# A fused attention, feed-forward and expert kernel: the dense part's steps written out, with scatters, norms, maxima and the output layer reordered

## The chip, the cores and the metric

The kernel runs on one core of one Trainium2 chip. The metric is the device time of one execution in microseconds (us).

## What is computed

Eight sequences of 256 tokens with 512 features pass through four residual layers, each behind a layer norm that has no weights.

```
x = x + xattn(layernorm(x), ctx)      # 32 heads of 16, 8 key/value groups, padding mask, softmax over keys
x = x + ffn(layernorm(x))             # ternary weights: silu(x w1) * (x w3), then w2; 1365 hidden units
x = x + channels(layernorm(x), ctx)   # softmax over a 512x512 matrix of channel scores, times ctx
x = x + experts(layernorm(x))         # router, top 4 of 32 experts, hidden 192
```

The norms ahead of layers 2, 3 and 4 are called LN2, LN3 and LN4 in the code.

## The kernel before

The program has a dense part (layers 1 to 3, the router and the scatter of rows to the experts' lists) and an expert part of 95 blocks of 128 rows. The change touches the dense part alone. Each engine (PE, DVE, ACT, POOL, and SP for transfers) runs its own list of instructions in the order in which the code writes it; semaphores are the only tie between them. An instruction that waits holds up all that stands behind it on its engine.

The dense part is a software pipeline over the eight sequences. One **step** b works on four of them at once:

- `back` (sequence b): feed-forward layer, LN3, channel layer, LN4, router and slots.
- `c` = b + 1: the attention scores' first pass ("scores A", in 32 units, only for the row maxima, reduced on DVE in L1063), the maxima's split into three float16 parts, the second pass ("scores B", in 16 units, exponentials on ACT), the product with the values, the output layer `wo`, and LN2.
- `d` = b + 2: norm 1 transposed, keys, values and queries.
- `e` = b + 3: loads, norm 1 (`front_norm`), and the context's high half (`context_high`).

The steps run from b = -1 to 7. On every engine steps -1 and 0 are written out, steps 1 to 4 are one hardware loop (`Fori` in `all_steps`), and steps 5 to 7 are written out again.

Within a step PE's order is: feed-forward up products in six pairs of hidden tiles (`hp` 0 to 5), with one unit of scores A after each product (L880, L773); the down product with the other units (L896); the transpose of the maxima (L780); the front of `d` (norm 1 transposed, keys, values, queries, L723); channel scores (L843) between units of scores B (L792, L795), value products (L829) and channel products (L853, L860); the transpose of LN4's rows and the router; the attention's transposes (L976, L732); the output layer; and the transpose of LN2's rows. Two marks are used below. **F** is the start of a step's first up product and **M** is the transpose of the maxima, after its last down product.

Float32 values go to PE as float16 high and low halves. ACT makes the high half, and DVE or POOL subtracts it to make the low one. POOL makes the low halves of the gated hidden units (`g_lo`, L508; DVE may not write `g32` of pair hp before `g_lo` of pair hp - 2), of the context (`ctx16`, L503) and of the rows (L492), raises variances to the power -1/2 for every norm (`rstd`, L447), adds a bias (L452), issues the eight indirect scatters of the last sequence's rows (L485), and converts eight chunks of expert weights a step (`split_chunk`, L468 to L474). ACT issues a chunk's store and the next load (`exchange_chunk`). A chunk's split waits for its load.

A norm of two token tiles is `add_and_norm`: for each tile an add, `bn_stats`, `bn_aggr`, the variance, a wait for POOL's `rstd`, and the scaling (L1011), one tile after the other.

The maxima go from DVE (`split_maxima`, L1074 to L1078) through DRAM to `q_stack` on SP's queue (`stack_maxima`, L378 and L381). Scores B wait for them.

## Time and profile before

| | us |
|---|---|
| median of 3 runs | 1568.2 (1566.56 to 1572.15) |
| the profiled execution | 1573.42 |
| its span, first to last instruction | 1571.7 |
| first F (step 0) | 182.97 |
| last F (step 7) | 1015.76 |
| PE busy | 1178.9 (75%) |
| DVE busy | 893.7 (57%) |
| POOL busy | 761.3 (48%) |
| ACT busy | 461.1 (29%) |

The profiled execution is one run of the program. A busy share is the share of the span in which an engine executed something. The expert part takes from about 1123 us to the end.

### The profile page before, as it was taken

The numbers are of one execution on the slowest core, as the hardware profiler recorded it, in microseconds if no ns is written. First come the engines' busy times: TensorE is split into PE (matmuls) and PEld (weight loads), VectorE is DVE, ScalarE is ACT, GpSimd is POOL, SyncE is SP. The second block draws the span as 40 slices with busy tenths as digits, with TensorE's granted clock in tenths as the row PEclk, the third lists the DMA queues.
The fourth block names the chain that finished last, engine by engine and source line by source line (L and its number), as shares of the span: only waits on it lengthen the run. The fifth ranks groups of instructions, "written<-read, shape, count | busy, mean of one in ns | idle before, by whom it ended". The sixth has DMA issues, their size and how long they took to land. (4 is left out here: it accounts for less than half of the span.)

```text
span 1571.7 us, 26680 instructions
## 1 busy us (share of the span) xinstructions
PE 1178.9 (75%) x7838; PEld 687.6 (44%) x7839; DVE 893.7 (57%) x3185; ACT 461.1 (29%) x813; POOL 761.3 (48%) x939
## 2 busy tenths in 40 slices
PE   0348799779599699689789797674098899999980
PEld 0214463453364364365365363341055455555550
DVE  8652585765675575675676574525244455545542
ACT  5004226116116115214314314312032333333330
POOL 2510275474574484575575484486323434544440
PEclk9958899889899799899889898887599999999995
DMA  8160624834844853753753852445699999877769
GB/s 320 51 127 20 164 97 135 247 121 131 222 156 133 203 174 103 185 201 107 179 195 111 203 182 84 154 156 196 234 382 353 278 301 229 151 136 128 133 106 327
DMA packets 137191, 279.64 MB, mean 178 GB/s; under 512 B 15117, under 2 KB 50645, under 8 KB 136602
## 3 DMA queue, kind: packets, MB, share of 16 engines
q1 hardware_dynamic: 73738, 120.97, 26.3%
q10 hardware_dynamic: 44304, 115.09, 22.0%
q0 software_dynamic: 19072, 42.68, 13.7%
q8 instruction: 32, 0.52, 0.1%
q14 instruction: 45, 0.37, 0.1%
HBM read 174.75 MB, written 117.32 MB: 186 GB/s over the span
## 5 line engine op out<-in xcount | busy, mean ns | idle before, releaser
L1656 PE MATMUL bank<-ring,xT 128*128 x1140 | 219.2, 329 | 17.7 <-issue 15.1
L1063 DVE CUSTOM_DVE_ANT_0 probs<-bank,mask_q 128x256 f16<-128x256 f32 x512 | 189.2, 419 | 43.6 <-issue 41.2
L474 POOL TENSOR_TENSOR w_out<-w_raw,w_out 128x512 f16<-128x512 f32 (+1 forms) x192 | 190.1, 1017 | 5.2
L1577 POOL DMA_INDIRECT acc_dram<-y,index x95 | 148.4, 1562 | 30.7 <-issue 21.8
L773 PE MATMUL bank<-k_stack,q_stack 65*128 65x256 f16 x512 | 112.5, 306 | 63.6 <-DVE row_max L1063 41.7
L1656 PEld LDWEIGHTS bank<-ring,xT 128*128 128x128 f16 x1140 | 107.7, 98 | 101.5 <-issue 59.2
L567 ACT ACTIVATE probs<-bank 128x1024 f32<-128x1024 f32 x128 | 127.8, 1024 | 74.3 <-PE bank L795 74.1
L1576 POOL TENSOR_TENSOR last_nothing<-ones 1x1 f16<-1x1 f16 x95 | 19.0, 200 | 212.7 <-ACT y L1608 114.9
L1687 PE MATMUL bank<-ring,hT 128*128 x475 | 118.4, 380 | 0.5 <-DVE hT L1820 0.5
L880 PE MATMUL bank<-xT,w1t 128*128 128x256 f16 x704 | 109.3, 309 | 10.1 <-ACT xT L603 6.2
L792 PE MATMUL bank<-mask_k,ident 128*128 128x512 f16 x256 | 101.1, 395 | 6.9 <-ACT probs L567 4.9
L880 PE MATMUL bank<-xT,w3t 128*128 128x256 f16 x704 | 105.1, 301 | 0.0
L795 PE MATMUL bank<-q_stack,k_stack 68*128 68x512 f16 x256 | 100.4, 392 | 0.0
L773 PEld LDWEIGHTS bank<-k_stack,q_stack 65*128 65x128 f16 x512 | 47.3, 105 | 112.2 <-DVE row_max L1063 73.7
L470 POOL CAST w_out<-w_raw 128x512 f16<-128x512 f32 (+1 forms) x192 | 96.2, 532 | 0.0
L1820 DVE COPY hT<-bank 128x384 f16<-128x384 f16 x95 | 34.0, 358 | 104.7 <-PE bank L1677 103.7
L447 POOL TENSOR_TENSOR rstd<-var_eps,neg_half 128x1 f32<-128x1 f32 x48 | 26.7, 556 | 134.9 <-DVE var_eps L1008 134.8
L627 ACT ACTIVATE shared<-bank,half_s 128x512 f32<-128x512 f32 (+1 forms) x48 | 31.3, 652 | 204.2 <-PE bank L880 204.2
L880 PEld LDWEIGHTS bank<-xT,w1t 128*128 128x128 f16 x704 | 75.9, 110 | 31.6 <-ACT xT L603 5.7
L896 PE MATMUL bank<-w2t,shared 128*128 128x512 f16 x352 | 89.6, 381 | 0.0
L1608 ACT ACTIVATE y<-bank,gain 128x512 f32<-128x512 f32 x95 | 65.3, 687 | 73.7 <-DMA acc_dram<-y,index 42.6
L732 PE MATMUL bank<-ident,xn 128*128 128x128 f32 x192 | 34.1, 316 | 66.2 <-DVE xn L1011 47.1
(239 smaller groups left out, 2243.6 us busy)
## 6 DMA issues: line engine op xcount, KB each, us to landing
w_dram<-w_out ACTq DMA_DIRECT2D x66, 640.0 KB
ring<-w_dram SPq DMA_DIRECT2D x32, 1280.0 KB, 10.9
x_rows<-xs_dram ACTq DMA_DIRECT2D x95, 264.0 KB, 4.5
w_raw<-gu ACTq DMA_DIRECT2D x64, 384.0 KB, 5.2
xs_dram<-zeros_dram SPq DMA_DIRECT2D x8, 1056.0 KB, 15.0
q_stack<-q_dram SPq DMA_DIRECT2D x32, 256.0 KB, 8.3
w_raw<-da ACTq DMA_DIRECT2D x32, 256.0 KB, 6.0
w_raw<-db ACTq DMA_DIRECT2D x64, 128.0 KB
```

The lines of the kernel that those rows point to most:

```text
L470: ins = pool.tensor_copy(dst, src)
L474: ins = pool.tensor_tensor(dst, src, high, ALU.subtract)
L567: act.activation(probs[:, u % PROBS], bank[:, 2 * (u % 2):2 * (u % 2) + 2, :].rearrange("p a n -> p (a n)"), ACT.Exp, scale=1.0 / 4.0).the ...
L773: last = pe.matmul(bank[:, 6 + u % 2, r * SEQ:(r + 1) * SEQ], q_stack[0:ROWS_A, h, qt * P:(qt + 1) * P], k_stack[0:ROWS_A, g, :], start=Tr ...
L792: pe.matmul(out.rearrange("p (a n) -> p a n", a=2), ident16[:], mask_k[:, kt, :].unsqueeze(1).to_broadcast([P, 2, SEQ]), start=True, stop= ...
L795: last = pe.matmul(out, k_stack[0:ROWS_B, g, kt * P:(kt + 1) * P], q_stack[0:ROWS_B, h:h + 2, :].rearrange("k h q -> k (h q)"), start=Fals ...
L880: last = pe.matmul(bank[:, 2 * (hp % 2) + which, a * SEQ:(a + 1) * SEQ], w[:, ft, h0:h0 + P], xT16[:, part, ft, :], start=(ft == 0 and par ...
L896: last = pe.matmul(bank[:, 4 + tt, :], g16[:, part, ht, tt * P:(tt + 1) * P], w2t[:, ht, :], start=(ht == 0 and part == HI), stop=(ht == H ...
L1063: last = dve.tensor_tensor_reduce(out=biased_scores[:, 2 * (u % 2) + r], in0=bank[:, 6 + u % 2, r * SEQ:(r + 1) * SEQ], in1=mask_q[:, qt, ...
L1577: pool.indirect_dma_start(out=acc_dram[u % 2], out_offset=bass.IndirectOffsetOnAxis(ap=index[:, u], axis=0), in_=y32[:, u % XBUFS, :], in_ ...
L1656: last = pe.matmul(bank[:, 2 + u % 2, 0:GU], xT[:, u % XBUFS, lp, ft, :], columns(slot, ft // 2, rp, ft % 2 * GU, GU), start=(ft == 0 and ...
L1687: last = pe.matmul(bank[:, 6 + u % 2, :], hT[:, u % 2, left_, :], columns(slot, half, part, 2 * GU, DM), start=(j == 0), stop=(j == len(pr ...
```

## The change

- **Steps.** `all_steps` writes out all nine steps on every engine; the hardware loop goes. SP's waits take constants.
- **Scatters.** POOL issues four scatters ahead of `g_lo` of pair 0 and four behind it. Chunk 0's split and the context's low half, which stood ahead of pair 0, move behind pairs 1 and 2, chunks 1 and 2 to pairs 3 and 4, chunk 3 behind LN3's rows. DVE's cast of the context moves from the head of the step to pair 2. ACT, not SP, waits for the scatters' landing, and exchanges chunk 4 ahead of LN3's rows.
- **Norm 3 and the maxima.** DVE begins LN3 ahead of the maxima's split and weaves the two, together with the low half of `d`'s front.
- **Norms.** All three add the second tile before or while the first waits for `rstd`.
- **Rows in place.** Norm 1 is written over `xin`; the next load of `x` so waits for PE's transposes of it. `front_norm` and `context_high` move from behind the output layer to ahead of LN4, and POOL's part of them too.
- **Router.** The expert membership (`members`) and `token` move behind the attention's scaling.
- **Output layer.** PE computes all three passes of token tile 0, then those of tile 1, and waits for halves of its operand; the up product too starts on the first half.

```diff
-    SPLIT_AT = {4: (1,), 5: (2, 3)}
-
-    EXCHANGE_AT = {0: 1, 2: 2, 5: 3}
+    SPLIT_AT = {1: 0, 3: 1, 4: 2}
+
+    EXCHANGE_AT = {0: 1, 3: 2, 5: 3}
...
-    def all_steps(eng, step):
-
-
-
-        for b in (-1, 0):
+    def all_steps(step):
+
+
+
+        for b in range(-1, BATCH):
             step(b)
-        with eng.Fori(1, BATCH - 3) as b:
-            step(b)
-        for b in range(BATCH - 3, BATCH):
-            step(b)
...
-            value = sp.snap(value)
-            sp.wait_ge(s["started"], 1)
-            sp.wait_ge(semaphore, value)
+            if value > 0:
+                sp.wait_ge(semaphore, value)
...
-        def load_next(e):
-
-            sp_wait(s["xf_ready"], 2 * e)
+        def load_rows(e):
+
+
+            sp_wait(s["f_transposed"], 2 * e)
             sp.dma_start(xin[:], pick(x_d, e).rearrange("(t p) d -> p t d", p=P)).then_inc(s["x_loaded"], 16)
+
+        def load_context(e):
...
-                load_next(e)
+                load_context(e)
             if c_too:
...
-            if back and not (isinstance(b, int) and b == 0):
-                sp_wait(s["xn_stored"], b * TT * TOPK * 16)
-                sp.sem_inc(s["rows_free"], 1)
+            if e_too:
+                load_rows(e)
...
-        def scatter_rows(b):
-
-            pool.wait_ge(s["slots_ready"], b + 1)
-            pool.wait_ge(s["rows_lo"], b * 4 + 4)
-            pool.tensor_tensor(pool_nothing[:, 0:1], ones16[0:1, 0:1], ones16[0:1, 0:1], ALU.add)
-            for tt in range(TT):
+        def scatter_rows(b, tt):
+
+            if tt == 0:
+                pool.wait_ge(s["slots_ready"], b + 1)
+                pool.wait_ge(s["rows_lo"], b * 4 + 4)
+                pool.tensor_tensor(pool_nothing[:, 0:1], ones16[0:1, 0:1], ones16[0:1, 0:1], ALU.add)
+            if True:
...
-                pool.wait_ge(s["ctx_hi"], b + 1)
-                pool.tensor_tensor(ctx16[:, LO], ctx_raw[:], ctx16[:, HI], ALU.subtract).then_inc(s["ctx_lo"], 1)
-                split_chunk(b, 0)
+                if b > 0:
+                    scatter_rows(b - 1, 0)
...
-                    if hp == 0 and not (isinstance(b, int) and b == 0):
-                        scatter_rows(b - 1)
-                    if hp == 2 and c_too:
-                        add_bias(b + 1)
-                    for k in SPLIT_AT.get(hp, ()):
-                        split_chunk(b, k)
+                    if hp == 0 and b > 0:
+                        scatter_rows(b - 1, 1)
+                    if hp in SPLIT_AT:
+                        split_chunk(b, SPLIT_AT[hp])
+                    if hp == 2:
+                        if c_too:
+                            add_bias(b + 1)
+                        pool.wait_ge(s["ctx_hi"], b + 1)
+                        pool.tensor_tensor(ctx16[:, LO], ctx_raw[:], ctx16[:, HI],
+                                           ALU.subtract).then_inc(s["ctx_lo"], 1)
                 inverse_deviation(b, LN3)
                 rows_low(b, LN3)
+                split_chunk(b, 3)
...
-                inverse_deviation(b, LN4)
-                rows_low(b, LN4)
-                split_chunk(b, 5)
-                split_chunk(b, 6)
             elif c_too:
                 add_bias(b + 1)
             if e_too:
                 deviations("f_stats", "f_rstd", var_epsf, rstdf, (b + 3) * TT)
                 context_low(b + 3)
+            if back:
+                inverse_deviation(b, LN4)
+                rows_low(b, LN4)
+                split_chunk(b, 5)
+                split_chunk(b, 6)
...
+                exchange_chunk(b, 4)
+                if b > 0:
+
+                    act.wait_ge(s["xn_stored"], b * TT * TOPK * 16)
                 rows_high(LN3, 0)
...
-                pe.wait_ge(s["hi_ready"], c * 6 + 2)
-                for passes in ((0, 1), (2,)):
-                    if passes == (2,):
-                        pe.wait_ge(s["lo_ready"], c * 6 + 2)
-                    for tt in range(TT):
-                        last = three(bank[:, tt, :], lambda p, i: xT16[:, p, i, tt * P:(tt + 1) * P],
-                                     lambda p, i: wo16[:, p, i, :], FT, passes, LEFT_LOW_LAST)
-                        if passes == (2,):
-                            last.then_inc(s["wo_ready"], 1)
+                for tt in range(TT):
+                    for j, (lp, rp) in enumerate(LEFT_LOW_LAST):
+                        for ft in range(FT):
+                            if ft % 2 == 0 and j != 1:
+                                pe.wait_ge(s[("hi_ready", "lo_ready")[lp]], c * 6 + 1 + ft // 2)
+                            last = pe.matmul(bank[:, tt, :], xT16[:, lp, ft, tt * P:(tt + 1) * P], wo16[:, rp, ft, :],
+                                             start=(j == 0 and ft == 0), stop=(j == 2 and ft == FT - 1))
+                    last.then_inc(s["wo_ready"], 1)
...
-                for tt in range(TT):
-                    steps.then(add(tt))
-                    normalise(xn, res, tt, stats, moments, var_eps, rstd, "stats_ready", "rstd_ready",
-                              batch * 3 * TT + ln * TT + tt, steps).then_inc(s["xn_ready"], 1)
+                first = batch * 3 * TT + ln * TT
+
+                def moments_of(tt):
+                    steps.then(dve.bn_stats(stats[:, tt], res[:, tt]), alone=True)
+                    steps.then(dve.bn_aggr(moments[:, tt], stats[:, tt]))
+                    dve.tensor_scalar(var_eps[:, tt:tt + 1], moments[:, tt, 1:2], EPS, None,
+                                      ALU.add).then_inc(s["stats_ready"], 1)
+
+                def apply(tt):
+                    dve.wait_ge(s["rstd_ready"], first + tt + 1)
+                    dve.tensor_scalar(xn[:, tt], res[:, tt], moments[:, tt, 0:1], rstd[:, tt:tt + 1],
+                                      ALU.subtract, ALU.mult).then_inc(s["xn_ready"], 1)
+
+                steps.then(add(0))
+                moments_of(0)
+                if waiting:
+                    waiting[0]()
+                else:
+                    steps.then(add(1))
+                apply(0)
+                if waiting:
+                    waiting[1]()
+                    steps.then(add(1))
+                moments_of(1)
+                if waiting:
+                    waiting[2]()
+                apply(1)
...
+            maxima = Chain(dve, s["m_step"], 3, c)
+
+            def first_maxima():
+                if c_too:
+                    split_maxima(c, maxima, 0)
+
+            def front():
+                if d_too:
+                    front_low(d)
+
+            def last_maxima():
+                if c_too:
+                    split_maxima(c, maxima, 1)
+
+            if back:
+
+                add_and_norm(b, LN3, add_ffn, (first_maxima, front, last_maxima))
+            else:
+                first_maxima()
+                front()
+                last_maxima()
...
+            if e_too:
+                front_norm(e)
+
+                dve.wait_ge(s["ctxT_saved"], d * 16 + 16)
+                context_high(e)
+            if back:
...
+                if back:
+                    members()
+                low_part(c, T_ATTN_OUT, 6)
+                if back:
+                    token()
                 if d_too:
                     place_values(d)
-                low_part(c, T_ATTN_OUT, 6)
-                if e_too:
-                    front_norm(e)
-
-                    dve.wait_ge(s["ctxT_saved"], d * 16 + 16)
-                    context_high(e)
                 dve.wait_ge(s["biased"], c + 1)
```

DVE, in step 0, around LN3 (before). `m` and `m_rest` are the maxima's parts, `xTf` the low half of `d`'s front.

```order
L1074 TENSOR_SCALAR m<-bank 64x128
L1075 SCALAR_TENSOR_TENSOR m_rest<-bank,m 64x128
L1077 CAST m<-m_rest 64x128
L1078 TENSOR_TENSOR m<-m_rest,m 64x128
L1042 TENSOR_TENSOR xTf<-bank,xTf 128x512 x2
L1105 SCALAR_TENSOR_TENSOR res<-bank,ffn_scale,res 128x512
L1006 BN_STATS stats<-res 128x6
L305 MEMSET nothing 1x1
L1007 BN_AGGR moments<-stats 128x2
L1008 TENSOR_SCALAR var_eps<-moments 128x1
L1011 TENSOR_SCALAR xn<-res,moments,rstd 128x512
```

DVE, the same place now. Ahead of these rows stand LN3's first add and its moments.

```order
L1074 TENSOR_SCALAR m<-bank 64x128
L1075 SCALAR_TENSOR_TENSOR m_rest<-bank,m 64x128
L1100 TENSOR_SCALAR xn<-res,moments,rstd 128x512
L1042 TENSOR_TENSOR xTf<-bank,xTf 128x512 x2
L1129 SCALAR_TENSOR_TENSOR res<-bank,ffn_scale,res 128x512
L1093 BN_STATS stats<-res 128x6
L303 MEMSET nothing 1x1
L1094 BN_AGGR moments<-stats 128x2
L1095 TENSOR_SCALAR var_eps<-moments 128x1
L1078 CAST m<-m_rest 64x128
L1079 TENSOR_TENSOR m<-m_rest,m 64x128
L1100 TENSOR_SCALAR xn<-res,moments,rstd 128x512
```

The first half of the split now stands between LN3's first moments and its first scaling, the second half between the second moments and the second scaling.

DVE, in step 0, from the router's last result to the attention's scaling (before); `inv_sum` is the softmax's inverse sum.

```order
L1195 CAST top_e<-idx 128x8
L1198 TENSOR_TENSOR shared<-top_e,expert_f 128x256
L1201 TENSOR_REDUCE member<-shared 128x64
L1203 TENSOR_SCALAR token_f<-token_f 128x2
L1212 RECIPROCAL inv_sum<-bank 128x16
L1216 TENSOR_TENSOR xn<-bank,inv_sum 128x4x4x16
L1212 RECIPROCAL inv_sum<-bank 128x16
```

DVE, the same place now:

```order
L1241 CAST top_e<-idx 128x8
L1268 RECIPROCAL inv_sum<-bank 128x16
L1272 TENSOR_TENSOR xn<-bank,inv_sum 128x4x4x16
L1268 RECIPROCAL inv_sum<-bank 128x16
L1272 TENSOR_TENSOR xn<-bank,inv_sum 128x4x4x16
L1268 RECIPROCAL inv_sum<-bank 128x16
L1272 TENSOR_TENSOR xn<-bank,inv_sum 128x4x4x16
L1268 RECIPROCAL inv_sum<-bank 128x16
L1272 TENSOR_TENSOR xn<-bank,inv_sum 128x4x4x16
L1248 TENSOR_TENSOR shared<-top_e,expert_f 128x256
L1251 TENSOR_REDUCE member<-shared 128x64
L1122 TENSOR_TENSOR xT<-bank,xT 128x512 x2
```

The two membership rows and `token_f` no longer stand ahead of the four pairs of attention rows.

POOL, in step 6, from the context's low half to pair 2's low half (before); `shared<-shared` is `g_lo`.

```order
L503 TENSOR_TENSOR ctx<-ctx_raw,ctx 128x1024
L468 TENSOR_TENSOR pool_nothing<-ones 1x1
L470 CAST w_out<-w_raw 128x4x128
L470 CAST w_out<-w_raw 128x4x64
L470 CAST w_out<-w_raw 128x512
L474 TENSOR_TENSOR w_out<-w_raw,w_out 128x4x128
L474 TENSOR_TENSOR w_out<-w_raw,w_out 128x4x64
L474 TENSOR_TENSOR w_out<-w_raw,w_out 128x512
L508 TENSOR_TENSOR shared<-shared 128x512
L481 TENSOR_TENSOR pool_nothing<-ones 1x1
L485 DMA xs_dram<-xs_row,slot_u 69632x528 x8
L508 TENSOR_TENSOR shared<-shared 128x512 x2
```

POOL, the same place now:

```order
L477 TENSOR_TENSOR pool_nothing<-ones 1x1
L481 DMA xs_dram<-xs_row,slot_u 69632x528 x4
L503 TENSOR_TENSOR shared<-shared 128x512
L481 DMA xs_dram<-xs_row,slot_u 69632x528 x4
L503 TENSOR_TENSOR shared<-shared 128x512
L463 TENSOR_TENSOR pool_nothing<-ones 1x1
L465 CAST w_out<-w_raw 128x4x128
L465 CAST w_out<-w_raw 128x4x64
L465 CAST w_out<-w_raw 128x512
L469 TENSOR_TENSOR w_out<-w_raw,w_out 128x4x128
L469 TENSOR_TENSOR w_out<-w_raw,w_out 128x4x64
L469 TENSOR_TENSOR w_out<-w_raw,w_out 128x512
```

The scatters now begin the step in two groups of four, and chunk 0 follows pair 1.

## Rows read from the trace of the kernel before

**Rows 1.** Windows from F to M of steps 0 to 6: bounds, length, busy times.

```profile
182.97:223.21 40.24, 39.33 (x284) 28.27 (x285) 32.32 (x175) 6.90 (x12) 25.16 (x32) 0.94 0.59 205
294.23:344.83 50.60, 41.38 (x284) 29.37 (x285) 35.35 (x182) 7.02 (x12) 35.12 (x41) 0.87 0.58 208
417.13:467.98 50.85, 42.70 (x285) 30.17 (x286) 35.77 (x182) 6.96 (x12) 36.17 (x44) 0.87 0.59 205
540.18:589.77 49.59, 42.67 (x285) 29.85 (x286) 33.89 (x182) 7.01 (x12) 33.77 (x42) 0.87 0.60 211
663.03:711.96 48.93, 41.60 (x285) 29.44 (x286) 33.76 (x182) 7.01 (x12) 33.69 (x41) 0.90 0.61 214
782.75:829.77 47.02, 42.42 (x284) 29.91 (x285) 36.03 (x182) 6.96 (x12) 35.98 (x44) 0.86 0.57 200
898.93:943.84 44.91, 41.41 (x284) 29.39 (x285) 35.74 (x182) 7.01 (x12) 37.38 (x47) 0.90 0.56 196
```

**Rows 2.** DVE's context cast, L1119: what ended its engine's idle time, us, times.

```profile
  issue: 17.8, 3
```

**Rows 3.** Timeline of DVE, step 5, pair 3: start, us, line, idle before.

```profile
808.78 0.69 DVE L1136 SCALAR_TENSOR_TENSOR shared<-shared,bank 128x512 f32<-128x512 f32 x1 [4.11 <-POOL shared L508]
```

**Rows 4.** POOL's groups by line, steps 1 to 6: busy us, mean ns, idle before.

```profile
L474 POOL TENSOR_TENSOR w_out<-w_raw,w_out 128x512 f16<-128x512 f32 x147 | 145.9, 1019 | 4.0
L470 POOL CAST w_out<-w_raw 128x512 f16<-128x512 f32 x145 | 72.7, 533 | 0.0
L485 POOL DMA_INDIRECT xs_dram<-xs_row,slot_u x48 | 46.8, 975 | 13.8 <-issue 13.8
L508 POOL TENSOR_TENSOR shared<-shared 128x512 f16<-128x512 f32 (+1 forms) x36 | 38.4, 1077 | 24.3 <-ACT shared L633 24.2
...
L452 POOL TENSOR_TENSOR xres<-xres,bo_row 128x1024 f32<-128x1024 f32 x6 | 14.1, 2346 | 0.0
L503 POOL TENSOR_TENSOR ctx<-ctx_raw,ctx 128x1024 f16<-128x1024 f32 x6 | 12.8, 2126 | 26.9 <-DVE ctx L1119 26.9
```

**Rows 5.** Timelines of POOL and DVE at the start of step 6.

```profile
898.55 0.19 POOL L468 TENSOR_TENSOR pool_nothing<-ones 1x1 f16<-1x1 f16 x1 [2.20 <-DMA w_raw<-db]
...
902.75 0.55 DVE L1248 CAST slot_u<-slot_f 128x8 uint32<-128x8 f32 x1
```

**Rows 6.** Timelines of PE and SP behind M of step 5.

```profile
841.39 1.89 PE L843 MATMUL bank<-xs_row,ctx 128*128 128x512 f16 x8 [2.18 <-ACT xs_row L608]
...
832.63 0.64 SPq L378 DMA_DIRECT2D m_dram<-m  x1
834.80 0.64 SPq L381 DMA_DIRECT2D q_stack<-m_dram  x2
```

**Rows 7.** Timelines of PE and DVE around the attention's scaling, step 5.

```profile
882.71 1.28 PE L732 MATMUL bank<-ident,xn 128*128 128x128 f32 x8 [2.61 <-DVE xn L1216]
...
877.72 1.27 DVE L1198 TENSOR_TENSOR shared<-top_e,expert_f 128x256 f32<-128x256 f32 x1
...
880.70 0.26 DVE L1212 RECIPROCAL inv_sum<-bank 128x16 f32<-128x16 f32 x1
```

**Rows 8.** Timelines of PE and DVE, output layer and LN2, step 5.

```profile
884.94 6.73 PE L723 MATMUL bank<-wo,xT 128*128 128x512 f16 x24 [0.95 <-ACT xT L603]
896.99 1.12 PE L732 MATMUL bank<-ident,xn 128*128 128x128 f32 x4 [2.30 <-DVE xn L1011]
...
890.94 0.69 DVE L1115 TENSOR_TENSOR res<-bank,xres 128x512 f32<-128x512 f32 x1 [5.22 <-PE bank L723]
```

**Rows 9.** Timeline of DVE: LN4's first add in step 5; norm 1 and context cast, step 4.

```profile
860.03 0.69 DVE L1110 SCALAR_TENSOR_TENSOR res<-bank,res 128x512 f32<-128x512 f32 x1 [6.47 <-PE bank L860]
...
769.37 0.68 DVE L1006 BATCH_NORM_STATS2 statsf<-xin 128x6 f32<-128x512 f32 x1
...
773.82 0.69 DVE L1003 CAST ctxT<-ctxT_raw 128x1024 f16<-128x1024 f32 x1
```

**Rows 10.** Timeline of DVE in step 7, LN3's first scaling.

```profile
1059.69 0.55 DVE L1011 TENSOR_SCALAR xn<-res,moments,rstd 128x512 f32<-128x512 f32 x1 [6.52 <-POOL rstd L447]
```

91 lines of the change are left out of this document (44 added, 47 removed).

## The prediction

> **What bounds the kernel now.** I read the profile by stage, because the busy shares of the whole run mix stages with different limits. Nothing in the expert part changes, so all of the answer lies between the first step and step 7. There PE is the engine that works most, but it does not work all the time; the question is where it waits, and on whom.
>
> The windows from F to M [rows 1] are the first view. The same PE work (284 or 285 matmuls each time) takes 40.24 us in step 0 and 50.60, 50.85, 49.59, 48.93, 47.02 and 44.91 us in steps 1 to 6, 291.90 us together. The reader is to see two things in these rows. PE's busy time hardly grows, so the rest is waiting. And step 0, which is the only one without scatters, is the only one near 40. Steps 2, 3 and 4, which are entered over the loop's edge, are among the longest; straight code follows in 5 and 6.
>
> Two causes show. At the loop's edge DVE's first instruction, the context cast, sat idle three times for 17.8 us in all, with "issue" as its releaser [rows 2]: no engine and no transfer kept it, so it is the jump itself. And in step 5 DVE waited 4.11 us before it could write pair 3's hidden units, for POOL's low half of pair 1 [rows 3]; POOL was issuing its eight scatters then. Here POOL is the bound of a stage in which its own busy share looks harmless.
>
> Behind M the timelines of step 5 show shorter waits: 2.18 us of PE for ACT's cast of LN3's rows [rows 6], 2.61 us for DVE's attention rows [rows 7], 0.95 us for ACT ahead of the output layer, and after it DVE's norm of two tiles in series, with PE idle 2.30 us before the second transpose [rows 8].
>
> **The change, part by part. F to M.** The loop's edges and the pair-3 stall both fall in this stage, so I price them together, by the work that is left on POOL. POOL's chain of a step starts when the slots are ready, at 903.30, which is F + 4.4 [rows 5]. It then holds eight scatters at (46.8 + 13.8) / 48 = 1.26 us, 10.1; six low halves at 1.08, 6.5; three chunks instead of the former three and one at the head, each 145.9 / 48 + 72.7 / 48 = 4.55 us, 13.7; the bias, 2.35; the context, 2.13 [rows 4]. That makes 34.8 us, and about 1 us for the first pair's high half, which ACT cannot deliver before the second pair starts: the last low half is out at F + 40.2. Behind it PE has one tile of down products, 12 matmuls and a unit of scores A, which at 6.73 / 24 = 0.28 us each is 3.4 [rows 8]. So M is at F + 43.6, if the chain starts on time. It may not: the chunk ahead of the scatters waited 2.20 us for its load and only began at 898.55 [rows 5], and F now comes earlier against that load; that adds up to 2.7. From below, the stage can't beat step 0's 40.2. Bounds for a stage are 41 and 46.3; I take 44.0, nearer to the chain's sum than to step 0, since the chain is made of measured pieces. Six stages then take 264.0 and the term is 291.9 - 264.0 = **27.9** (bounds 45.9 and 14.1). The pair-3 stall goes: four scatters and pair 0 are 6 us, so pair 1's low half is out near F + 19, while DVE wants it near F + 22. The bound moves from the middle of the up products to the tail of the down products. If this cover fails, DVE's unit reductions stop behind the waiting write, and PE with them.
>
> **LN3 and the maxima.** In step 5 M is 829.77. The maxima's split is out at 832.6, stored and reloaded in two hops of which the first takes 834.80 - 832.63 = 2.2 us [rows 6]; scores B start when PE ends the channel scores, 843.3 or M + 13.5. Now LN3's scaled rows are 4 us earlier, so PE's 2.18 us wait goes: it could start scores B at M + 11.3. But the split's second half stands behind the front's low half and the second tile's moments, 3.5 us later, at M + 6.2 to 6.8, and two hops of 2.2 and an issue of 0.6 behind that come to M + 11.2 to 11.8. These two small transfers also meet others now, the load of x and chunk 4's exchange, which stood elsewhere. What is queued behind the wait is all of scores B and, behind the exponentials, the whole rest of the step. The gain is between 2.2 and a loss of 1; I take 1.0 for each of steps 0 to 4 and 2.0 for steps 5 and 6, which load no x: 5 x 1.0 + 2 x 2.0 = **9.0**.
>
> **Norm 1 ahead of LN4.** It takes 769.37 to 774.51, 5.1 us [rows 9], and the place it moves to holds 6.47 us of idle DVE [rows 9]. But POOL must serve it after its last channel half, and then makes the context's low half while LN4 asks for its first `rstd`; I work this out as 1.3 us late, less 0.7 that the woven norm gives back. PE reaches LN4's transpose just when the rows are ready today, so there is no slack: a cost of 0.6 in steps 0 to 4, **-3.0**. Nothing is gained where it leaves, as DVE waited for PE there anyway.
>
> **Router.** The membership and token rows fill DVE from 877.72 to 880.70, though PE's transposes were ready [rows 7]. Behind the attention rows they are hidden by ACT's cast. PE's 2.61 us wait [rows 7] shrinks to about 0.3: 2.3 in steps 0 to 6, **16.1**. The membership's own user, the positions, waits behind the output layer and has time.
>
> **Output layer and LN2.** Starting on the first half of the operand gives 0.5 of the 0.95 [rows 8]. LN2's first add came 6.0 us after the layer's start, and the second tile was scaled at 12.0 [rows 8], 3.0 for each tile. Tile 0 is now done half-way, near 3.6 to 4.1; tile 1 still at 6.7. Add 0.7, the first scaling 0.5 and the second tile's 2.4 behind that: 10.3, a gain of 1.7. The up product on its first half gives 0.5 more. That is 2.7 in steps -1 to 6, 8 x 2.7 = **21.6**.
>
> **Step 7.** DVE waited 6.52 us for `rstd` behind POOL's chunks [rows 10]. One chunk fewer stands ahead of it, 4.55, so I take **4.0**.
>
> **The rest.** Loop registers and SP's constants lie beside longer waits and cost nothing; the scatters' landing is long past when ACT asks for it. The first load of x into `xin` now waits for PE's transposes, some 3 us, in front of a 98 us start that waits for other transfers.
>
> The sum is 27.9 + 9.0 - 3.0 + 16.1 + 21.6 + 4.0 = 75.6. Against the profiled execution's own 1573.4 this gives 1497.8. That execution is 5.2 above the median of the runs shown, so the forecast for a median is 1492.6, say **1493**.
>
> **A rule against the change.** The scatters' issue takes 975 ns on average over 48 [rows 4], whatever DVE ran beside it. The Trainium skill (SBUF — State Buffer, "SBUF: two separate sides") says that a two-port copy of DVE locks POOL out of the ports through which it writes descriptors, and it gives about 620 ns growing to some 3100 ns. By that rule the first four scatters, now beside DVE's slot computation and casts, could each take 2.5 us more, 10 us a step, and 60 of the 75 us would be gone, near 1553. The rows show no scatter that slow, so far.
>
> **Rivals.** (A) POOL holds the stage: the chunk loads come late in every step, M stays at F + 46.3, and the maxima's hops are slowed so that LN3 gives nothing. For it: the 2.20 us wait [rows 5]. Against it: only some steps had that wait. It costs 13.8 + 9.0, so 1516; with a second late chunk, up to 1535. (B) POOL is not the bound, because the chain's pieces overlap and the first high half is earlier; stages take 41.5, 15 us less, and PE keeps its full clock (0.86 to 0.90 from F to M in steps with waits against 0.94 in step 0 [rows 1]), worth 5 to 10 more: 1470. (C) The scatters are held as the rule has it, by DVE's copies beside them: 1553. (D) Slower: code that is never repeated has to be brought in all the time. If each engine stopped for it as DVE does at the loop's edge, 5.9 us each time, then two stops a step on DVE or PE over 8 steps would cost 94 and outweigh the gain: 1587. It decides from 9.5 us a step upward. Against it: steps 5 to 7 are written out already and are the shortest of their kind [rows 1], and the releaser "issue" never stood at the head of one of them [rows 2].
>
> **How the numbers follow.** The forecast's own case (1478 to 1508) gets 0.50, A 0.24, B 0.15, C 0.06, D 0.05. Low and high are set where about 2 in 10 is left out: 1468 takes in B, 1536 takes in A with its second late chunk. Faster by over 0.3% (4.7 us, about what a measurement of this kernel can tell) is all of the first four cases, 0.93, less a little for a mixture of C and D; the same 0.02, slower 0.05.
>
> **What would show it.** In the profile of the changed kernel: F to M near 44 in steps 1 to 6, no idle time with "issue" at a step's head, and PE's remaining wait in this stage at the down products' low half, for POOL. DVE's wait at pair 3 is gone. PE's wait for LN3's rows is gone and a new one stands before the first unit of scores B, for `q_stack`. PE's wait ahead of the attention's transpose falls from 2.6 to under 0.5. LN4's rows are late by half a microsecond in steps 0 to 4. The forecast is wrong if a step's chunk loads set POOL's pace, if PE waits several microseconds for the maxima, or if a step has stops on PE or DVE that no engine ends.

## The result and the profile after

The changed kernel takes 1495.8 us, the median of 4 runs (1494.5 to 1497.1), against 1569.8 us (1566.6 to 1572.2) for the kernel before on the same chip: a ratio of 0.953, with a 95% interval of 0.951 to 0.955. The forecast was 1493. The sum came out; two of its terms did not, by more than 15 us each and in opposite directions, so the close agreement is luck.

First the page of the changed kernel: span, and busy time of each engine.

```profile
span 1494.4 us, 25326 instructions
...
PE 1151.8 (77%) x7838; PEld 669.9 (45%) x7839; DVE 855.4 (57%) x3185; ACT 461.3 (31%) x813; POOL 757.2 (51%) x939
```

PE is busy 27 us less and DVE 38 us less with the same work, so part of the gain is work that ran faster, not only waits that went.

The windows from F to M of steps 0 to 6 (bounds, length, busy time of PE, its weight loads, DVE, ACT and POOL, granted clock, DMA share, GB/s) answer to [rows 1].

```profile
177.95:218.47 40.52, 38.72 (x285) 27.30 (x286) 34.04 (x177) 7.25 (x13) 24.60 (x29) 0.96 0.55 195
279.74:326.69 46.95, 40.61 (x284) 27.95 (x285) 34.86 (x184) 7.19 (x13) 37.02 (x45) 0.93 0.66 247
391.33:437.89 46.56, 41.96 (x285) 28.72 (x286) 34.87 (x184) 7.19 (x13) 36.76 (x45) 0.88 0.65 242
499.31:546.74 47.43, 41.26 (x285) 28.28 (x286) 34.87 (x184) 7.19 (x13) 36.60 (x45) 0.90 0.64 238
609.50:657.07 47.57, 41.34 (x285) 28.41 (x285) 34.78 (x184) 7.18 (x13) 36.80 (x45) 0.91 0.65 240
719.95:768.93 48.98, 41.52 (x284) 28.43 (x285) 34.86 (x184) 7.30 (x13) 37.10 (x45) 0.90 0.62 222
830.23:879.16 48.93, 43.34 (x285) 29.60 (x285) 34.83 (x184) 7.30 (x13) 37.13 (x45) 0.87 0.66 236
```

Steps 1 to 6 take 286.4 us together instead of 291.9. The forecast had 264. Then the other stage, from M to the next F, the sum of seven windows, before:

```profile
sum 500.65, PE 391.34 PEld 193.01 DVE 298.50 ACT 215.26 POOL 245.67; mean PE 55.91 PEld 27.57 DVE 42.64 ACT 30.75 POOL 35.10
```

and after:

```profile
sum 436.42, PE 371.50 PEld 186.60 DVE 258.50 ACT 213.70 POOL 233.44; mean PE 53.07 PEld 26.66 DVE 36.93 ACT 30.53 POOL 33.35
```

Here 64.2 us are gone, where the forecast had some 41. With 5.0 us ahead of the first F, 5.5 less 0.3 from F to M and 2.9 behind the last F this makes the 77.3 us between the spans; between the medians it is 74.1. Most of the 5.0 us needs no change in the code: a version of the kernel before whose code is the same up to there (its clearing transfers are moved, in later steps only; see the experiments) has its first F at 178.58, against 182.97 before and 177.95 now.

**Why F to M stayed long.** POOL's timeline at the head of step 5 (start, length, line; in brackets the idle time before and what ended it):

```profile
725.46 0.18 POOL L463 TENSOR_TENSOR pool_nothing<-ones 1x1 f16<-1x1 f16 x1 [7.36 <-DMA w_raw<-db]
...
730.38 1.05 POOL L481 DMA_INDIRECT xs_dram<-xs_row,slot_u  x1 [0.16 <-issue]
...
741.90 1.17 POOL L503 TENSOR_TENSOR shared<-shared 128x512 f16<-128x512 f32 x1
```

F is 719.95. The last chunk of the step before, chunk 7, is split only when its load has landed; POOL waits 7.36 us for that, and 5.9 to 8.2 in every one of steps 1 to 6. The eight scatters stand behind it on POOL, so the first begins at F + 10.4, not at F + 4.4, and the low half of pair 1 at F + 22. PE's timeline shows where that ends:

```profile
744.61 0.39 PE L775 MATMUL bank<-k_stack,q_stack 65*128 65x256 f16 x2 [1.88 <-DVE row_max L1063]
750.28 0.39 PE L775 MATMUL bank<-k_stack,q_stack 65*128 65x256 f16 x2 [1.11 <-DVE row_max L1063]
755.86 0.61 PE L775 MATMUL bank<-k_stack,q_stack 65*128 65x256 f16 x2 [3.84 <-DVE row_max L1063]
```

The releaser named is DVE's reduction, but DVE itself stood behind its write of the hidden units, which waits for POOL's low halves (pairs 3, 4 and 5):

```profile
743.17 0.69 DVE L1158 SCALAR_TENSOR_TENSOR shared<-shared,bank 128x512 f32<-128x512 f32 x1 [1.83 <-POOL shared L503]
748.84 0.69 DVE L1158 SCALAR_TENSOR_TENSOR shared<-shared,bank 128x512 f32<-128x512 f32 x1 [1.07 <-POOL shared L503]
754.68 0.42 DVE L1158 SCALAR_TENSOR_TENSOR shared<-shared,bank 128x256 f32<-128x256 f32 x1 [3.43 <-POOL shared L503]
```

So this wait did not go, it grew. All of DVE's waits for POOL's low halves in steps 1 to 6 (us in all, times, the longest), in the kernel before:

```profile
DVE shared L1136 <- POOL shared L508: 20.3, 7, 6.9
```

in the changed kernel, and in a version of it (both cures, below) where the scatters start in time:

```profile
DVE shared L1158 <- POOL shared L503: 30.5, 17, 3.4
DVE shared L1160 <- POOL shared L503: 1.4, 4, 0.6
```

Why the load is late stands in the windows of the same trace, on both sides of the step's end; the two numbers at the right are the DMA share and GB/s.

```profile
660.00:705.00 45.00, 40.13 (x272) 18.90 (x269) 25.94 (x76) 26.84 (x43) 29.09 (x40) 1.00 0.41 133
705.00:730.00 25.00, 20.47 (x138) 13.46 (x135) 18.07 (x72) 5.05 (x8) 8.42 (x12) 0.93 1.08 270
```

The transfer engines are 0.41 busy in the 45 us before and full in the 25 us in which this load runs. In step 6's approach the clearing transfers are issued 3 us ahead of it on SP, and the load itself at 820.46, to land at 836.6:

```profile
817.14 0.61 SPq L414 DMA_DIRECT2D xs_dram<-zeros_dram  x1
817.79 1.74 SPq L417 DMA_DIRECT2D acc_dram<-zeros_dram  x1
```

Two distances changed. The load used to be issued 13.8 to 14.2 us ahead of F in steps 1, 2, 5 and 6, in which POOL waited for it; now it is 9.5 to 10.0. And from its issue to the end of POOL's wait it took 12.4 to 13.6 us before and takes 13.8 to 16.2 now.

**Why M to F shrank more than forecast.** Two things run faster. One is PE at the output layer, windows of PE alone (busy, clock, DMA share), from the layer's start to the next F, before in step 4 (M at 711.96) and now in step 5:

```profile
768.67:775.35 6.68, 6.68 (x25) 0.77 1.17 182
775.35:782.75 7.40, 2.05 (x15) 0.72 0.81 296
```

and after:

```profile
820.03:825.28 5.25, 5.25 (x25) 1.00 1.28 92
825.28:830.23 4.95, 1.59 (x14) 0.93 1.10 266
```

The first is 2.4 GHz granted for part of the stretch and 1.2 for the rest; the second is 2.4 throughout. What PE did just before the layer differs in the wait for the attention's rows, 2.75 us in that step before and 0.48 after. In the seven stages the layer's 24 products took 6.7 to 8.2 us each time before, at granted clocks from 0.65 to 0.79, and take 5.4 at 1.00 in all seven now: 51.0 us together against 37.9. The kernel before has one case of the short wait itself: in step -1 it was 0.54 us, and the products took 5.35 at a granted clock of 1.00.

```profile
168.90 5.35 PE L723 MATMUL bank<-wo,xT 128*128 128x512 f16 x24 [0.95 <-ACT xT L603]
```

The other is DVE beside POOL's splitting. Groups of DVE's instructions of the kernel before, from 223 to 1016 us (busy, mean ns):

```profile
L1198 DVE TENSOR_TENSOR shared<-top_e,expert_f 128x256 f32<-128x256 f32 x7 | 8.9, 1270 | 0.2
L1203 DVE TENSOR_SCALAR token_f<-token_f 128x2 f32<-128x2 f32 x7 | 7.8, 1108 | 0.0
L1078 DVE TENSOR_TENSOR m<-m_rest,m 64x128 f16<-64x128 f32 x7 | 7.4, 1056 | 0.2
```

and of the changed kernel:

```profile
L1248 DVE TENSOR_TENSOR shared<-top_e,expert_f 128x256 f32<-128x256 f32 x7 | 2.9, 415 | 0.0
L1079 DVE TENSOR_TENSOR m<-m_rest,m 64x128 f16<-64x128 f32 x7 | 2.0, 283 | 0.2
```

The same instruction on the same shape takes 1270 ns in one place and 415 in the other. In the first place POOL was splitting a chunk beside it. Not every instruction is slowed there: the reduction between L1198 and L1203 (`TENSOR_REDUCE`, 128x256) took 0.61 us in step 5 before and takes 0.59 now.

### The profile page after: what moved, and what is told of

It is laid out like the page before. It is cut to its first block and busy times, and to the rows that moved or that the text cites. A ratio compares the mean times of both kernels' runs of the same rounds, so it can differ in the third digit from the quotient of the medians.

```text
span 1494.4 us, 25326 instructions
## 1 busy us (share of the span) xinstructions
PE 1151.8 (77%) x7838; PEld 669.9 (45%) x7839; DVE 855.4 (57%) x3185; ACT 461.3 (31%) x813; POOL 757.2 (51%) x939
## 5 line engine op out<-in xcount | busy, mean ns | idle before, releaser
L897 PE MATMUL bank<-w2t,shared 128*128 128x512 f16 x352 | 103.3, 422 | 8.0 <-POOL shared L503 5.8
L881 PE MATMUL bank<-xT,w1t 128*128 128x256 f16 x704 | 103.3, 296 | 3.6 <-ACT xT L605 3.5
L881 PE MATMUL bank<-xT,w3t 128*128 128x256 f16 x704 | 93.4, 278 | 0.0
L1864 DVE TENSOR_TENSOR h<-silu,bank 128x192 f32<-128x192 f32 x95 | 33.6, 354 | 88.4 <-ACT silu L1653 88.4
L881 PEld LDWEIGHTS bank<-xT,w1t 128*128 128x128 f16 x704 | 70.9, 104 | 22.9 <-issue 5.2
```

The lines of the kernel that those rows point to most:

```text
L881: last = pe.matmul(bank[:, 2 * (hp % 2) + which, a * SEQ:(a + 1) * SEQ], w[:, ft, h0:h0 + P], xT16[:, part, ft, :], start=(ft == 0 and par ...
L897: last = pe.matmul(bank[:, 4 + tt, :], g16[:, part, ht, tt * P:(tt + 1) * P], w2t[:, ht, :], start=(ht == 0 and part == HI), stop=(ht == H ...
```

## The experiments

All times are medians; the ratio is to the kernel before on the same chip, whose median there was 1565.3 to 1567.0. The changed kernel itself ran beside a before of 1569.8, so differences to it are uncertain by some 4 us, and small ones are checked by the traces. F, M and the first scatter of each step are read from the timelines; the columns are means over steps 1 to 6, and over the seven stages for M to F.

| kernel | first scatter | F to M | M to next F | us | ratio, 95% |
|---|---|---|---|---|---|
| before | F + 17.2 | 48.7 | 71.5 | 1565 to 1570 | 1 |
| before, steps written out | F + 16.1 | 48.1 | 70.5 | 1566.4 | 0.997 to 1.002 |
| before, zeros early | F + 16.9 | 48.2 | 71.9 | 1571.6 | 1.002 to 1.006 |
| **changed** | F + 9.9 | 47.7 | 62.3 | 1495.8 | 0.951 to 0.955 |
| changed, loop back | F + 9.9 | 48.1 | 62.5 | 1503.3 | 0.958 to 0.963 |
| changed, adds of LN2 and LN4 serial | F + 9.9 | 47.3 | 62.6 | 1493.7 | 0.950 to 0.956 |
| changed, LN3 behind the maxima | F + 9.6 | 47.2 | 61.8 | 1493.8 | 0.951 to 0.957 |
| changed, output layer by passes | F + 8.1 | 45.7 | 63.9 | 1499.2 | 0.955 to 0.961 |
| changed, membership back | F + 6.9 | 44.7 | 65.6 | 1503.3 | 0.957 to 0.964 |
| changed, zeros early | F + 6.4 | 44.4 | 62.2 | 1472.9 | 0.938 to 0.943 |
| changed, chunk 7's load early | F + 3.1 | 42.8 | 66.9 | 1498.6 | 0.953 to 0.959 |
| both cures | F + 4.0 | 43.3 | 63.1 | 1469.1 | 0.934 to 0.943 |
| both cures, membership back | F + 3.6 | 42.7 | 63.2 | 1469.2 | 0.935 to 0.941 |
| both cures, scatters in one group | F + 11.2 | 47.6 | 63.2 | 1505.6 | 0.959 to 0.965 |

The table holds the main finding. Of the kernels in the new order, F to M follows the first scatter, from 42.8 us at F + 3.1 to 47.7 at F + 9.9. And the later F comes (membership back, by passes), the less POOL has to wait for the load.

**Zeros early.** SP issues the clearing transfers behind the keys' and queries' stores.

```diff
             if d_too:
                 store_keys_queries(d)
+            if back:
+                sp.dma_start(... zeros_dram ...)   # both clearing transfers
...
-            if back:
-                sp.dma_start(... zeros_dram ...)
```

> The changed kernel with one edit on SP's queue: the two clearing transfers of a step (1056 KB and 512 KB of zeros) are issued behind the keys' and queries' stores instead of at the step's end. Theory 1 (the last chunk's load is late because it shares the transfer engines, busy share 1.0 to 1.3 from 705 to 725 us, with the key, query and zero transfers; POOL waits 5.9 to 8.2 us for it in steps 1 to 6, and the eight scatters stand behind that chunk): 1.5 MB leave that stretch, at some 400 GB/s 4 us, so POOL's wait falls from about 7 us to 2 to 4, the scatters start 3 to 4 us earlier and steps 1 to 6 each lose 3: 1474 to 1482. Theory 2 (the stage from F to M is held by the work on POOL itself, and when it starts matters little, or the key and query transfers alone hold the load): 1490 to 1497.

Measured: 1472.9, ratio 0.940 (0.9375 to 0.9426), 23 us under the changed kernel (20 by the ratios). POOL's wait in step 5:

```profile
707.56 0.33 POOL L463 TENSOR_TENSOR pool_nothing<-ones 1x1 f16<-1x1 f16 x1 [3.35 <-DMA w_raw<-db]
```

It is 3.35 us instead of 7.36. The crowd on the transfer engines is what made the load late, and the scatters behind it what made F to M long.

**Chunk 7's load early.**

```diff
                 inverse_deviation(b, LN4)
+                split_chunk(b, 5)
                 rows_low(b, LN4)
-                split_chunk(b, 5)
...
+            if back:
+                exchange_chunk(b, 7)
             if c_too:
                 exponentials(c, (14, 15))
...
-            if back:
-                exchange_chunk(b, 7)
```

> The changed kernel with chunk 5 split ahead of LN4's low rows instead of behind them, and chunk 7's load issued by ACT ahead of the last two exponentials instead of behind the attention's rows. Theory 1 (the late load of chunk 7 puts off the scatters and with them every low half of the stage): the load is issued some 8 us earlier, ahead of the crowd on the transfer engines, POOL splits chunk 7 between LN2 and F + 2.5 and the scatters start at F + 4.4 instead of F + 10.2; F to M falls from 47.7 to 42 to 44 in steps 1 to 6, 1462 to 1474. Theory 2 (POOL's chain is set by its own length from F on): moving chunk 7 ahead saves no more than 1 us a step, 1489 to 1496.

Measured: 1498.6. F to M fell by 30 us in six steps, as theory 1 had it, and the time did not move: M to F gave 32 us back. PE's and ACT's timelines at the end of step 5's stage:

```profile
816.23 3.14 PE L830 MATMUL bank<-probs,v_ones 128*32 128x512 f32 x16 [3.44 <-ACT probs L569]
```

```profile
814.24 1.94 ACT L569 ACTIVATE probs<-bank 128x1024 f32<-128x1024 f32 x2 [2.26 <-issue]
```

ACT's three issues now stand ahead of the last two exponentials, and PE waits 3.44 us for these instead of 1.22. The value products behind the longer wait take 3.14 us instead of 1.92, at a granted clock of 0.59 instead of 1.00:

```profile
816.23:819.37 3.14, 3.14 (x17) 0.59 1.18 167
```

The last loss is on DVE, in the second scaling of LN2:

```profile
832.63 1.85 DVE L1099 TENSOR_SCALAR xn<-res,moments,rstd 128x512 f32<-128x512 f32 x1 [0.67 <-POOL rstd L442]
```

```profile
832.70 1.50 POOL L465 CAST w_out<-w_raw 128x512 f16<-128x512 f32 x3
```

Since the load is there, POOL begins the split just as DVE scales, and the scaling takes 1.85 us instead of 0.55. In the changed kernel the late load had kept POOL away from it. The three losses make 2.2, 1.2 and 1.3 us in this step, and the stages lost 4.6 on average.

**The kernel before, steps written out** (and SP's waits with constants), and **the changed kernel with the loop back** (steps 1 to 4 in a hardware loop on every engine).

```diff
-        for b in (-1, 0):
-            step(b)
-        with eng.Fori(1, BATCH - 3) as b:
-            step(b)
-        for b in range(BATCH - 3, BATCH):
+        for b in range(-1, BATCH):
             step(b)
```

> The kernel before with one edit: all nine steps written out on every engine, and SP's waits with constants. Theory 1 (DVE's three stops at the loop's edge, 17.8 us, each hold the context's cast, the slots and so the scatters): the stops go and 12 to 18 us with them, 1551 to 1558. Theory 2 (the stops lie beside POOL's own waits for chunk loads, which come right behind them): 0 to 6 us, 1562 to 1570. Theory 3 (code that is never repeated has to be brought in, at a price): slower than 1570.

Measured: 1566.4, ratio 0.9999 (0.9974 to 1.0023). The three stops of 17.8 us [rows 2] are gone and the time is the same: theory 2. F to M of steps 1 to 6 fell by 3 us only. In its trace the last F comes 12 us earlier than in that of the kernel before; the medians show nothing of it, so a difference of this size between two traces is not yet one between the kernels.

> The changed kernel with the hardware loop back for steps 1 to 4 on every engine. Theory 1 (the late load of chunk 7 now sets when the scatters start, near F + 10.2, and hides a DVE that is 5 to 7 us late with the slots, which it wants at F + 4.4): 0 to 6 us over three edges, 1496 to 1502. Theory 2 (a stop at the edge holds DVE and PE itself, whatever POOL does): the full 15 to 20 us, 1511 to 1516.

Measured: 1503.3, 7.5 over the changed kernel, a little over what theory 1 allowed; in the profiled execution the last F is 2.4 us later. DVE again stops at each edge, 5.6 to 5.7 us and 3.0 once more some 39 us later, now in the reductions:

```profile
508.30 0.06 DVE L1067 MEMSET reduce_started<- 1x1 f32 x1 [5.61 <-issue]
```

The first scatter is at F + 9.9 with and without the loop, so most of a stop hides behind chunk 7's load. Of its 17 us of stops at the edges the loop's price is 7.5 here, and of 17.8 in the kernel before nothing.

**Membership back.** The two membership rows and `token_f` stand ahead of the attention's scaling.

```diff
+                members()
+                token()
...
-                if back:
-                    members()
                 low_part(c, T_ATTN_OUT, 6)
-                if back:
-                    token()
```

> The changed kernel with the router's membership and token rows back ahead of the attention's scaling, as before. Theory 1 (PE's wait of some 2.7 us ahead of the attention's transposes comes back, and with it the lower clock under the output layer, whose 24 products took 6.6 to 6.7 us behind such a wait and 5.3 without it): 2.2 and 1.4 us in each of steps 0 to 6, 25 in all, 1515 to 1524. Theory 2 (the wait alone, the clock has another cause): 15 to 16 us, 1508 to 1513.

Measured: 1503.3, 7.5 us slower, below both theories; the last F of its trace is 4.3 us later. In the profile M to F grows by 22.7 us over seven stages, the wait ahead of the attention's transposes by 2.1 in each and the output layer's products from 5.4 to between 5.9 and 7.4 at a clock of 0.72 to 0.90: theory 1's pieces. But F to M shrinks by 18.2, since F comes later and finds the load further on. So a price read off one stage was right there and not paid in the end.

**Output layer by passes** (product as before, norm as changed), **serial adds** (LN2's and LN4's second add behind the first scaling), and **LN3 behind the maxima**.

```diff
-                for tt in range(TT):
-                    for j, (lp, rp) in enumerate(LEFT_LOW_LAST):
+                for passes in ((0, 1), (2,)):
+                    for tt in range(TT):
```

> The changed kernel with the output layer's product by passes over both token tiles, as before; the norm stays as changed. Theory 1 (tile 0 is then complete after 20 of 24 products instead of 12, so LN2's first add comes some 1.6 us later and the second tile's scaling about 1.2 later): 8 steps by 1.2 to 1.6, 1505 to 1509. Theory 2 (the second tile alone sets the end, and its product ends at the same time in both orders): 0 to 3 us, 1494 to 1499.

Measured: 1499.2, 3.4 slower by the medians, 8 by the ratios, and 0.3 at the last F of its trace: not settled between the theories. M to F grows by 10.9 us in seven stages, F to M shrinks by 12.4 in six: the same exchange as above.

```diff
-                else:
-                    steps.then(add(1))
                 apply(0)
-                if waiting:
-                    waiting[1]()
-                    steps.then(add(1))
+                if waiting:
+                    waiting[1]()
+                steps.then(add(1))
```

> The changed kernel with LN2's and LN4's second add behind the first tile's scaling, as before; LN3 stays woven. Theory 1 (LN2's second tile is 0.6 us later, LN4's second tile waits for nobody): 8 steps by 0.6, 1499 to 1502. Theory 2 (the add lies beside the product of tile 1 and costs nothing, or the norm at LN4 holds PE too): at most 1 us, or 10 us.

Measured: 1493.7 (1487.9 to 1497.5). No loss: the second tile reaches PE at the same time in both, 9.0 us behind the layer's start. Theory 2.

```diff
-            if back:
-
-                add_and_norm(b, LN3, add_ffn, (first_maxima, front, last_maxima))
-            else:
-                first_maxima()
-                front()
-                last_maxima()
+            first_maxima()
+            last_maxima()
+            front()
+            if back:
+                add_and_norm(b, LN3, add_ffn)
```

> The changed kernel with the maxima's whole split and the low half of the next front ahead of LN3, LN3's second add still ahead of its first scaling. Theory 1 (PE waits about 2 us for LN3's rows again, and no longer 1.2 to 2.7 us for the maxima in front of scores B): the first scores B start 0.5 to 1.6 us later in each of steps 0 to 6, 1499 to 1507. Theory 2 (the maxima's way through DRAM is what holds scores B, and it starts 3 us earlier): 1488 to 1495.

Measured: 1493.8. PE gets LN3's rows 0.9 us later (9.8 behind M instead of 8.9) and starts scores B 0.3 us earlier. The weave as such gains nothing.

**Both cures.** Zeros early; chunk 5 ahead of LN4's low rows; chunk 7's load behind the last two exponentials; and POOL splits chunk 7 behind LN2's second scaling.

```diff
+            if back:
+                exchange_chunk(b, 7)
             if c_too:
                 keep_raw(c, 1)
...
                 if c_too:
+                    pool.wait_ge(s["xn_ready"], b * 6 + 8)
                 split_chunk(b, 7)
```

> The changed kernel with both cures of the late load, without what the second one cost: zeros issued behind the keys' and queries' stores; chunk 5 split ahead of LN4's low rows; chunk 7's load issued by ACT behind the last two exponentials; and POOL splits chunk 7 only when DVE has scaled LN2's second tile. Theory 1 (two costs gave the earlier attempt's gain back: ACT's three issues ahead of the last exponentials, and POOL's split beside DVE's last scaling, 1.85 us instead of 0.55): F to M 42.5 to 43.5 as in that attempt, M to the next F 61 to 62 as in the changed kernel, 1458 to 1468. Theory 2 (M to the next F grows whenever F to M shrinks, since DVE and the transfers are late in its stead): 1470 to 1480, no better than the zeros alone.

Measured: 1469.1, ratio 0.939 (0.934 to 0.943), the fastest here by its median; zeros alone gave 1472.9, and their intervals overlap. Between the two theories: F to M is at 43.3, but M to F is 63.1. PE's timeline shows what stands at both ends now:

```profile
709.69 1.86 PE L883 MATMUL bank<-xT,w1t 128*128 128x256 f16 x8 [1.63 <-DMA q_stack<-q_dram]
...
750.28 1.04 PE L899 MATMUL bank<-w2t,shared 128*128 128x512 f16 x4 [1.50 <-POOL shared L503]
```

F itself waits for the queries' transfer, 0.6 to 2.2 us in steps 1 to 6. That this transfer shares the engines with the load that was brought forward is the likely reason, not a tested one: its median from issue to landing is 10.9 us here, and 8.2 with the zeros alone. And M waits for POOL at the down product, as the forecast's chain had it.

**The kernel before, zeros early.** The same edit on SP's queue.

> The kernel before with one edit: the two clearing transfers of a step behind the keys' and queries' stores. Theory 1 (in the kernel before, chunk 7's load had some 13 us from its issue until POOL asked, and POOL waited 0.2 to 2.2 us for it; the transfers bind only once the steps are shorter): 0 to 10 us, 1556 to 1567. Theory 2 (the crowd on the transfer engines cost the kernel before as much as the changed one): 20 us or more, under 1547.

Measured: 1571.6, ratio 1.004 (1.0015 to 1.006), not faster. POOL no longer waits for chunk 7's load in any of its steps, and nothing is gained. This transfer became a bound only with the change.

**Both cures, membership back**, and **scatters in one group** (all eight behind pair 0).

> The version with both cures, and the router's membership and token rows back ahead of the attention's scaling. In the changed kernel this edit cost 7.5 us, although M to the next F grew by 23 us over seven steps, since F to M shrank by 18 meanwhile. Theory 1 (the late load gave that back; here the scatters start with the slots, at a fixed distance from F, and nothing is given back): 15 to 25 us over the version without it, 1484 to 1494. Theory 2 (part of any such cost is always given back in the next stage): 6 to 9 us, 1475 to 1478.

Measured: 1469.2, no loss at all: both theories fall. PE's wait for the attention's rows did not come back (2.78 us from transposes to transposes, as without the edit). The groups of DVE from 223 to 1016 us say why. First the changed kernel with membership back, then both cures with membership back:

```profile
L1248 DVE TENSOR_TENSOR shared<-top_e,expert_f 128x256 f32<-128x256 f32 x7 | 8.9, 1269 | 0.2
L1255 DVE TENSOR_SCALAR token_f<-token_f 128x2 f32<-128x2 f32 x7 | 7.7, 1104 | 0.0
```

```profile
L1250 DVE TENSOR_TENSOR shared<-top_e,expert_f 128x256 f32<-128x256 f32 x8 | 3.4, 425 | 0.3
L1257 DVE TENSOR_SCALAR token_f<-token_f 128x2 f32<-128x2 f32 x8 | 1.3, 156 | 0.0
```

With chunk 5 split earlier, POOL is through with chunk 6 before DVE comes to the last two of these rows; they take 0.58 us together instead of 2.4, and DVE is ready before PE's transposes.

> The version with both cures, and all eight scatters behind the low half of pair 0, as before. Theory 1 (the first group fills the time until ACT has pair 0's high half, near F + 9, and POOL's chain sets M): four scatters of 1.27 us come later in each of steps 1 to 6 and M with them, DVE waits for POOL at pair 3 again: 4 to 5 us a step, 1493 to 1499. Theory 2 (DVE, the unit reductions and PE's own work set M now): 0 to 5 us in all, 1468 to 1474.

Measured: 1505.6, 36 us slower, more than theory 1 had. Between the profiled executions 27 us lie ahead of the last F and 7 behind it, in a seventh step that theory 1 left out and in the expert part. The first scatter is at F + 11.2, and POOL idles ahead of pair 0's low half, in step 4:

```profile
622.61 1.15 POOL L501 TENSOR_TENSOR shared<-shared 128x512 f16<-128x512 f32 x1 [8.66 <-ACT shared L636]
```

DVE waits for POOL again, at pairs 3, 4 and 5 (1.23, 1.06 and 3.08 us). Filling this idle time is worth more than any other edit tried. The price is against a slot left empty; in the kernel before the context's low half and chunk 0's split stood there.

## Why the prediction was right, and where it was not

- **F to M: 27.9 forecast, 5.5 measured.** The term that failed is the start of POOL's chain. The working took F + 4.4 and allowed 2.7 us for a late load, from one row in which the wait was 2.20 us [rows 5]; it became 5.9 to 8.2. The text had the reason in hand ("F now comes earlier against that load") and priced it by today's wait. It is made up of two parts: F came 4.2 us nearer to the load's issue (from 14.0, in the steps with a wait, to 9.8), and the load itself took 1.9 longer. Rival A named this mechanism and bounded it at F + 46.3; it was F + 47.7. The length of the chain was right: where the scatters start with the slots, M is at F + 43.3 and 42.8 against the forecast's 43.6, and PE's wait stands at the down product (both cures).
- **The loop's edges.** They were priced within the same 27.9, by their stops of 17.8 us. Written out in the kernel before they are worth nothing that can be measured, in the changed one 7.5 by the medians. And steps 2 to 4 of the kernel before stay the long ones when they are written out (48.7, 50.8 and 48.1 us), so the edge was not what made them long.
- **The pair-3 stall.** The forecast had it go. In step 5 it fell from 4.11 us [rows 3] to 1.83, but 1.07 and 3.43 came at pairs 4 and 5, and over steps 1 to 6 DVE's wait for POOL grew from 20.3 us to 30.5. With both cures pair 3 waits for nothing in step 5 and pair 5 for 0.63. The two groups are what fills POOL's idle time: 36 us in the kernel with both cures.
- **LN3 and the maxima: 9.0 forecast, 11.3 measured** (M to the first scores B: 97.2 us before and 86.0 after). The new wait for `q_stack` is there, 1.1 to 2.7 us in steps 0 to 5 and 0.25 in step 6, as told. The weave was not what gained: without it the sum is 84.0. The maxima's last row took 1.27 us beside POOL's split of a chunk in step 5, and 0.28 with the chunk behind LN3's rows. The second add ahead of the first scaling is likely the other part; for LN3 it was not tried alone.
- **Norm 1 ahead of LN4: a cost of 3.0 forecast, none seen.** From the first scores B to the last value products the seven stages take 235.3 us before and 233.8 after.
- **Router: 16.1 forecast, 15.2 seen** from the first of the attention's two groups of transposes to the second (34.7 to 19.5 over seven stages). Undone alone, the edit costs 7.5 in the changed kernel and nothing in the one with both cures. The 3 us on DVE [rows 7] were 1 us of work and 2 us of standing beside POOL.
- **Output layer and LN2: 2.7 a step forecast, 5.0 seen** (xn's transposes to F: 120.5 us before and 85.6 after over seven stages, 35 / 7). The sum left the product at step 5's 6.7 us. Step 5 was the fastest of the seven (mean 7.3), and behind a shorter wait the clock is 1.00 and the 24 products take 5.4. That is 13.1 us in seven stages, most of the 16 that the forecast lacked. Membership back speaks for the wait as the cause: with it the products take 5.9 to 7.4 again; both cures with membership back, where the wait did not return, keep 5.4. Of the rest, the order by tiles is worth 10.9 us in this stage over seven steps, little of it in time, and the early add nothing.
- **Step 7: 4.0 forecast, 2.9 seen** behind the last F. The wait for `rstd` fell from 6.52 us to 0.68 as told, and LN3's first scaling came at F + 39.2 instead of 43.9. With the scatters in one group it came at F + 43.5 with no more of that wait, so the gain hangs on the scatters' order as well, which the forecast did not count here.
- **The rule against the change.** The scatters took 1012 ns on average over 48, against 975 before [rows 4]; the longest took 1.47 us. The Trainium skill's rule on DVE locking POOL out (SBUF — State Buffer, "SBUF: two separate sides") has 620 ns grow to some 3100; nothing of that size is here. The Trainium skill (SBUF — State Buffer, "Who interferes with whom") also says that whichever of the two issues first keeps the shared ports for its whole instruction. For DVE's rows beside POOL's split the trace agrees: 1270 against 415 ns.
- **Rival D** found nothing: from 180 us to the end of step 7 neither PE nor DVE stands over 2 us at "issue" in the written-out code, and the kernel before takes the same time in both forms.

So the two large misses, 22.4 us lost from F to M and 23.2 gained from M to F, were not independent. The part of the stage from the load's issue to F is the part that shrank beyond the forecast, by 2.3 us a step, and this is about half of the 4.2 by which F came nearer to the issue. But nothing made the two equal. With the zeros early F to M is 44.4, close to the forecast's 44.0, and the kernel takes 1472.9: with its first term right, the sum would have been some 20 us too high. What stays open: what the moves of norm 1 and the start on operand halves are worth, which no experiment undid alone, and whether POOL or the transfers would bind next at 1469.

## What to carry to other kernels

- When edits shorten a stage, list the transfers whose issue and landing do not move with it, and price them by the new distance and not by today's wait; an experiment that shortens one stage and looks at the others shows which.
- A short DVE instruction whose time in the trace is a multiple of the same shape elsewhere is one that stands beside POOL's work. Moving POOL's work off it can be worth more than moving DVE's.
- The worth of one edit depends on what binds behind it: the same three rows cost 7.5 us in one kernel and nothing in another.

## What the runs showed of the hardware

- DVE's `TENSOR_TENSOR` on 128x256 takes 0.42 us alone and 1.27 beside POOL's split, a `TENSOR_SCALAR` on 128x2 0.16 and 1.10, and the scaling of 128x512 0.55 and 1.85. A `TENSOR_REDUCE` on 128x256 took 0.59 and 0.61.
- At a DMA share of 1.08 chunk 7's load kept POOL until 13.8 to 16.2 us after its issue, where the median of the chunk loads of 384 KB is 5.0 us; 1.5 MB of clearing transfers moved out of the way made it 10.3 to 13.0.
- PE's 24 output products took 5.4 us at a granted clock of 1.00 behind a wait of 0.5 us, and 6.7 to 8.2 at 0.65 to 0.79 behind one of 2.3 to 2.8.
- A jump of the hardware loop stopped DVE 5.2 to 6.9 us. Removing three such stops changed a time of 1566 us by nothing.
